# Down projection of tiles 1 to 7 by seven block products instead of eight, in an attention and gated-MLP layer

### What is the reference?

```python
x = _layernorm(x + attn(x, W_qkv, W_out))          # 16 heads of 64, rotary, window 128
gate = jnp.einsum('bsd,hd->bsh', x, w_gate / 127)  # hidden 3072
up   = jnp.einsum('bsd,hd->bsh', x, w_up / 127)
h    = silu(gate) * up
x = _layernorm(x + jnp.einsum('bsh,dh->bsd', h, w_down / 127))
```

### Which lines change?

The product of h (512 tokens by 3072) with the down weights (3072 by 1024) is cut in two along the tokens (rows w = 0, 1 against 2, 3), along the hidden dimension (12 chunks of 128 each) and along the output features. For tiles 1 to 7 the eight products of such blocks become seven, of combined blocks, each done for two rows: fourteen products of 12 matmuls, where there were eight blocks of 24. The combinations of the weights are made once, during tile 1: four replace the blocks in `wd`, three are written to a DRAM buffer and streamed in for tiles 1 to 6 (fifteen loads of 512 KB each time: nine through the ring of the gate and up weights, six laid into idle parts of the input and y buffers; one set of three serves two products) and, from buffers that have come free, for tile 7. The combinations of h are made on VectorE, part of them among the gate and up products and part in the attention stage. Each product is added to its output row by VectorE, or first accumulated in its PSUM bank on top of the product before; a bank is taken up again when that row's addition has read it. Attention of row 1 is turned into a second buffer, y is kept in f16 instead of bf16, and the order of additions, stores and loads around is changed to match. Tile 0 keeps the eight blocks.

```diff
+SEQ = [(2, 0), (6, 0), (1, 0), (5, 0), (3, 0), (4, 0), (7, 0), (7, 1), (2, 1), (6, 1), (5, 1), (1, 1), (3, 1), (4, 1)]
+TAIL = [(6, 0), (2, 0), (1, 0), (5, 0), (3, 0), (7, 0), (4, 0), (7, 1), (6, 1), (2, 1), (1, 1), (5, 1), (3, 1), (4, 1)]
+TARGET = {1: (1, 1, -1), 2: (0, 1, -1), 3: (0, 1, 1), 4: (0, 0, 1), 5: (1, 1, 1), 6: (1, 0, -1), 7: (1, 0, 1)}
+FORMS_NEEDED = {(6, 0): 4, (1, 0): 4, (3, 0): 5, (1, 1): 6, (6, 1): 7, (3, 1): 8}
...
+def product_bank(k, i):
+    m, pair = order_of(k)[i]
+    if k == NK - 1:
+        return 7 if m in (2, 5, 7) or (m, pair) == (4, 1) else 6
+    return 7 if m in (2, 5) or (m, pair) == (7, 0) else 6
...
+        def h_form(k, m, pair):
+            if m == 2:
+                return h4[:, 0:KC, pair, :]
+            if m == 4:
+                return h4[:, KC:HC, pair, :]
+            if m == 7:
+                return h4[:, KC:HC, pair + 2, :]
+            if m == 5:
+                return h4[:, 0:KC, pair + 2, :]
+            if pair == 1:
+                return {1: h4[:, 0:KC, 0, :], 6: h4[:, 0:KC, 2, :], 3: h4[:, KC:HC, 0, :]}[m]
+            if m == 3:
+                return by_chunk(yfb[:, 2048:3584])
+            return by_chunk(qkb[:, 0:1536] if m == 6 else qkb[:, 1536:3072])
...
+            def product(k, i, c0=0, c1=KC):
+                m, pair = order_of(k)[i]
+                t, tail, n = k + 2, k == NK - 1, 14 * k
+                ringed, laid = RING_OF.get((m, pair)), ASIDE.get((m, pair))
+                if c0 == 0:
+                    if (m, pair) in FORMS_NEEDED:
+                        e.wait_ge(G["hform"], 8 * k + FORMS_NEEDED[m, pair])
+                    if m == 5:
+                        e.wait_ge(G["hsum"], KC * (k + 1))
+                    if k == 0 and i == 0:
+                        e.wait_ge(G["wform"], 24)
+                    if tail:
+                        if i >= 2:
+                            e.wait_ge(G["m_ad"], n + i - 1)
+                        if m in (6, 3):
+                            e.wait_ge(G[f"tail{m}"], 48)
+                    elif i in (8, 9):
+                        e.wait_ge(G["r1"], 8 * t + i - 7)
+                    elif i >= 2:
+                        e.wait_ge(G["m_ad"], n + {2: 2, 3: 1, 4: 3, 5: 5, 6: 4, 7: 6, 10: 9, 11: 10, 12: 12, 13: 13}[i])
+                for c in range(c0, c1):
+                    if m not in (3, 6, 7):
+                        x, half = {1: (c, 0), 2: (c, 1), 4: (KC + c, 0), 5: (KC + c, 1)}[m]
+                        rhs = wd3[:, x, 512 * half:512 * half + 512]
+                    elif tail and m != 7:
+                        rhs = tail_home[m][:, 512 * c:512 * c + 512]
+                    elif laid is not None and not tail:
+                        if c % 4 == 0:
+                            e.wait_ge(G[f"aside{c // 4}"], 16 * (2 * k + laid + 1))
+                        rhs = aside[c // 4][:, 512 * (c % 4):512 * (c % 4) + 512]
+                    else:
+                        r = stream_slot(t, c // 4 if tail else 3 * ringed + c // 4)
+                        if c % 4 == 0:
+                            e.wait_ge(gu_ld[r % 3], 16 * (r // 3 - 3))
+                        rhs = gu[r % 3][:, 512 * (c % 4):512 * (c % 4) + 512]
+                    mm = e.matmul(out=bank(product_bank(k, i)), lhsT=h_form(k, m, pair)[:, c, :], rhs=rhs,
+                                  start=(c == 0 and m in (2, 6, 7)), stop=(c == KC - 1), skip_group_check=True)
+                    if c in (3, 7) and (m, pair) in IN_RING and not tail:
+                        mm.then_inc(G["used"], 1)
+                if c1 == KC:
+                    mm.then_inc(G["m_mm"], 1)
...
+                    if t > 1:
+                        k = t - 2
+                        if p == 0:
+                            product(k, 0)
+                        scores(t, 2 * p + 1)
+                        if p == 0:
+                            product(k, 1)
+                        elif p == 1:
+                            product(k, 2)
+                            product(k, 3, 0, 6)
+                        elif p == 2:
+                            product(k, 3, 6, KC)
+                            product(k, 4)
+                        elif p == 3:
+                            product(k, 5)
+                            product(k, 6)
+                        elif p == 4:
+                            product(k, 7)
+                            outp(t, 0)
+                        elif p == 5:
+                            product(k, 8)
+                            product(k, 9)
+                            product(k, 10)
+                        elif p == 6 and t < NT - 1:
+                            product(k, 11)
+                            outp(t, 1, (0,))
+                            product(k, 12)
+                            outp(t, 1, (1,))
+                        elif p == 6:
+                            outp(t, 1, (0,))
+                            product(k, 11)
+                            outp(t, 1, (1,))
+                        elif t < NT - 1:
+                            product(k, 13)
+                            outp(t, 2)
+                        else:
+                            product(k, 12)
+                            outp(t, 2)
+                        continue
...
+            def sum_h(t, hc):
+                e.wait_ge(G["h"], 24 * t + hc + 1)
+                e.tensor_tensor(out=h_sb[:, hc * TILE + 256:(hc + 1) * TILE],
+                                in0=h_sb[:, hc * TILE + 256:(hc + 1) * TILE],
+                                in1=h_sb[:, hc * TILE:hc * TILE + 256], op=ALU.add).then_inc(G["hsum"], 1)
...
+            def form_1(k, pair, nth, c0=0, c1=KC):
+                if c0 == 0 and pair == 0:
+                    e.wait_ge(G["qk_mm"], 16 * min(k + 3, NT))
+                if pair == 1:
+                    e.wait_ge(G["m_mm"], 14 * k + order_of(k).index((2, 0)) + 1)
+                    e.wait_ge(G["hform"], 8 * k + nth - 1)
+                e.wait_ge(G["hsum"], KC * k + c1)
+                e.tensor_tensor(out=h_form(k, 1, pair)[:, c0:c1, :], in0=h4[:, c0:c1, pair + 2, :],
+                                in1=h4[:, KC + c0:KC + c1, pair + 2, :], op=ALU.subtract).then_inc(G["hform"], 1)
...
+            def form_6(k, pair, nth, c0=0, c1=KC):
+                if pair == 1:
+                    e.wait_ge(G["m_mm"], 14 * k + order_of(k).index((5, 0)) + 1)
+                e.wait_ge(G["hform"], 8 * k + nth - 1)
+                e.tensor_tensor(out=h_form(k, 6, pair)[:, c0:c1, :], in0=h4[:, c0:c1, pair, :],
+                                in1=h_form(k, 1, pair)[:, c0:c1, :], op=ALU.subtract).then_inc(G["hform"], 1)
...
+            def form_3(k, pair, nth):
+                if pair == 1:
+                    e.wait_ge(G["m_mm"], 14 * k + order_of(k).index((4, 0)) + 1)
+                e.wait_ge(G["hform"], 8 * k + nth - 1)
+                e.tensor_tensor(out=h_form(k, 3, pair), in0=h4[:, KC:HC, pair, :],
+                                in1=h_form(k, 1, pair), op=ALU.subtract).then_inc(G["hform"], 1)
...
+            def form_w(n):
+                c, step = 2 * (n // 4), n % 4
+                w11, w12 = wd3[:, c:c + 2, 0:512], wd3[:, c:c + 2, 512:1024]
+                w21, w22 = wd3[:, KC + c:KC + c + 2, 0:512], wd3[:, KC + c:KC + c + 2, 512:1024]
+                if n == 0:
+                    e.wait_ge(G["form_st"], 16 * 9)
+                if step == 0:
+                    e.tensor_tensor(out=w21, in0=w21, in1=w22, op=ALU.subtract).then_inc(G["wform"], 1)
+                elif step == 1:
+                    e.tensor_tensor(out=w12, in0=w11, in1=w12, op=ALU.subtract).then_inc(G["wform"], 1)
+                elif step == 2:
+                    e.wait_ge(G["wform"], n)
+                    e.tensor_tensor(out=w11, in0=w11, in1=w22, op=ALU.add).then_inc(G["wform"], 1)
+                else:
+                    e.wait_ge(G["wform"], n)
+                    e.tensor_tensor(out=w22, in0=w11, in1=w12, op=ALU.subtract).then_inc(G["wform"], 1)
...
+            def add(k, i):
+                m, pair = order_of(k)[i]
+                part, half, sign = TARGET[m]
+                w, tail, n = pair + 2 * part, k == NK - 1, 14 * k + i
+                row, hs = row_buf(k, w), slice(half * 512, (half + 1) * 512)
+                among = same_target(k, i)
+                if not tail and (m, pair) in ((2, 0), (6, 0), (7, 1), (2, 1)):
+                    e.wait_ge(row_st(w), {0: 32 + 32 * k, 1: 48 + 32 * k, 2: 16 * k, 3: 32 + 16 * k}[w])
+                if tail and (m, pair) in ((2, 0), (7, 1)):
+                    e.wait_ge(row_st(w), 32 + 32 * k if w == 0 else 32 + 16 * k)
+                e.wait_ge(G["m_mm"], n + 1)
+                if among[0] < i:
+                    e.wait_ge(G["m_ad"], 14 * k + among[0] + 1)
+                kept = w == 1 and k == NK - 2
+                if kept:
+                    e.wait_ge(G["y1"], 1)
```

(172 more changed lines are left out.)

419 lines of the change are left out of this document (297 added, 122 removed).

### Where does the old version spend its time?

How to read it: one execution, slowest core, us unless ns; L and a number is a source line. 1 busy time by engine, 2 the same in 40 slices (tenths; PEclk the granted TensorE clock), 3 DMA queues, 4 the chain that set the end, 5 groups by cost and what they waited for, 6 DMA issues and landing times.

```text
span 1556.0 us, 24118 instructions; the slowest of 8 cores (1551.5 to 1556.0 us)
## 1 busy us (share of the span) xinstructions
PE 1524.3 (98%) x8888; PEld 725.9 (47%) x8888; DVE 623.9 (40%) x1041; ACT 462.8 (30%) x679; POOL 213.5 (14%) x398
## 2 busy tenths in 40 slices
PE   6899999999999999999999999999999999999998
PEld 2444445444454444544445444454445444455444
DVE  0663127423364323632247322572326623266213
ACT  1542233322333223332233322433224322233110
POOL 7002120011101111011110121101111011100100
PEclk9999999999999999999999999999999999999999
DMA  9998985498856989379883898748987489783911
GB/s 150 203 195 157 159 128 111 87 174 155 141 97 97 173 154 142 79 123 167 151 136 70 144 172 143 122 90 136 173 142 129 86 140 170 123 143 80 166 26 55
DMA packets 126531, 205.68 MB, mean 132 GB/s; under 512 B 56528, under 2 KB 64848, under 8 KB 126416
## 3 DMA queue, kind: packets, MB, share of 16 engines
q0 software_dynamic: 62624, 157.31, 64.4%
q1 hardware_dynamic: 63792, 46.82, 11.9%
HBM read 316.81 MB, written 16.78 MB: 214 GB/s over the span
## 4 chain that ended last, share of the span: by engine, by line
PE 95%; DMA 2%; ACT 1%; DVE 1%; issue 0%; POOL 0%; SPq 0%; DVEq 0%; ACTq 0%; POOLq 0%
PE sc L536 42%; PE dn L421 21%; PE dn L490 7%; PE dn L334 5%; PE pvb L334 5%; PE dn L341 3%; PE pvb L341 2%; PE sc L334 2%; PE sc L382 2%; PE pvb L401 2%; DMA wv<-wv_d 1%; DMA gu<-wgu_d 1%; PE sc L341 1%; DMA rotb<-qraw 0%; ACT wd L666 0%
## 5 line engine op out<-in xcount | busy, mean ns | idle before, releaser
L536 PE MATMUL sc<-y_fm,gu 128*128 128x512 bf16 (+1 forms) x2656 | 585.8, 376 | 1.9 <-DMA gu<-wgu_d 1.5
L536 PEld LDWEIGHTS sc<-y_fm,gu 128*128 128x128 bf16 x2656 | 258.5, 98 | 310.4 <-issue 2.8
L901 DVE TENSOR_TENSOR h_sb<-pt,sc 128x512 bf16<-128x512 bf16 x190 | 130.6, 688 | 622.3 <-PE sc L536 590.0
L421 PE MATMUL dn<-wd,h_sb 128*128 128x512 bf16 x1512 | 337.7, 379 | 0.0
L701 ACT ACTIVATE pt<-sc,consts 128x512 bf16<-128x512 f32 x190 | 130.6, 688 | 321.2 <-PE sc L536 321.1
L421 PEld LDWEIGHTS dn<-wd,h_sb 128*128 128x128 bf16 x1512 | 142.6, 98 | 169.7
L666 ACT ACTIVATE pt<-sc,consts 128x1024 f16<-128x1024 f32 x112 | 129.7, 1201 | 214.9 <-PE sc L382 214.9
L1044 POOL DMA_DIRECT2D gu<-wgu_d x165 | 87.7, 531 | 612.0 <-PE sc L536 571.9
L490 PE MATMUL dn<-wo,attn_fm 128*128 128x512 f16 x496 | 112.1, 379 | 0.0
L862 DVE SCALAR_TENSOR_TENSOR r<-dn,consts,y_tm 128x512 f32<-128x512 f32 x62 | 46.6, 751 | 107.7 <-PE dn L421 107.7
L805 DVE TENSOR_TENSOR pt<-pt,mask 128x1024 f16<-128x1024 f16 x112 | 74.6, 686 | 22.8 <-ACT pt L666 21.3
(11 more groups left out here) (167 smaller groups left out, 1160.4 us busy)
## 6 DMA issues: line engine op xcount, KB each, us to landing
gu<-wgu_d POOLq DMA_DIRECT2D x165, 512.0 KB, 6.8
qk<-wqk_d POOLq DMA_DIRECT2D x96, 256.0 KB, 7.4
out_tm<-r SPq DMA_DIRECT2D x31, 512.0 KB, 3.5
rotb<-qraw SPq DMA_DIRECT2D x224, 64.0 KB, 5.6
xt<-x_tm POOLq DMA_DIRECT2D x30, 256.0 KB, 6.1
x<-x_fm POOLq DMA_DIRECT2D x14, 512.0 KB, 13.0
wd<-wgu_d POOLq DMA_DIRECT2D x12, 512.0 KB, 70.3
wd<-wd_d POOLq DMA_DIRECT2D x24, 256.0 KB, 10.8
```

The costliest lines, as they stand in the source:

```text
L421: mm = e.matmul(out=bank(D_BANK[p]), lhsT=h_sb[:, hc * TILE + w * 128:hc * TILE + (w + 1) * 128], rhs=wd[:, hc * 1024 + half * 512:hc * 10 ...
L536: mm = e.matmul(out=bank(b0 + part)[:, w0 * 128:w1 * 128], lhsT=wt[:, part * 1024 + dc * 128:part * 1024 + (dc + 1) * 128], rhs=y_fm[:, dc ...
L901: e.tensor_tensor(out=h_sb[:, hc * TILE:(hc + 1) * TILE], in0=a_sb[hc % 2], in1=bank(gu_bank(t, hc) + 1), op=ALU.mult).then_inc(G["h"], 1)
```

### How fast was the old version?

| what | value |
|---|---|
| time, median of 3 runs | 1557.55 us (1557.47 to 1558.98) |
| span of the profiled execution | 1556.0 us (cores 1551.5 to 1556.0) |
| PE busy | 1524.3 us, 98% of the span |
| DVE / ACT / POOL busy | 623.9 (40%) / 462.8 (30%) / 213.5 us (14%) |
| chain that ended last | PE 95%, DMA 2% |
| down projection, matmuls of 512 columns (L421) | 1512 |
| DMA moved / read from HBM | 205.68 MB / 316.81 MB |
| queue q0 (POOL's) / q1 (SP's), share of 16 DMA engines | 64.4% / 11.9% |

### What happened to the run time?

Change in run time: +0.86%.

The changed kernel is slower: a ratio of 1.0086 to the kernel before, 95% interval 1.0054 to 1.0118. Its six executions took 1564.09 to 1595.79 us (median 1585.22 us), those of before mostly 1557.5 to 1559.0 us. Over all cores of the executions compared, the median core took 1558.7 us, before 1556.0 us. Forecast were 1531 us and a gain.

A forecast was written before the change was run, and what follows sets the result against it. TensorE was taken to bound the kernel: 1557.5 us less 37.0 us of matmuls plus 10 us back from VectorE stalls and the tail gave 1530.5 us. Predicted 1531 us, range 1519 to 1552.

The forecast's parts named there:

- 1531 us and a gain: Whole kernel: predicted 1531 us, range 1519 to 1552; faster 0.82, within 0.2% 0.05, slower 0.13.
- 168 matmuls instead of 192, 37 us off TensorE: Down products of seven tiles: 24 matmuls fewer in each, 5.29 us each time, 37.0 us less on TensorE.
- About 10 us back through VectorE: Attention stages: added evictions (4.5 us) and sums (4.1 us) stall TensorE 1.5 us in six tiles, 1 us in tail.
- 5.3 less 1.5 us: Each of six tiles: the attention stage shrinks by 5.3 us, about 1.5 us of TensorE stall comes back.
- 27 us were forecast: Whole kernel: 37.0 us less on TensorE, with 10 us back through VectorE's stalls and the tail.
- DMA is unlikely to matter, since the streamed weights are already bf16: Attention stages: fifteen more 512 KB loads per tile, 7.9 MB, thought unlikely to slow it, as bf16 reads half the bytes.
- its strongest rival: Attention stages: streamed loads need 55 us where 29 us idle, up to 26 us lost per tile, near 1680 us; called unlikely.

### Why was the prediction wrong?

The main cause of the slowdown is DMA that comes late, not arithmetic. With all streamed loads taken out in tiles 1 to 6 and the x and gate loads back at the start of the attention stage, the same fourteen products, additions and sums ran at 0.9888 of the kernel before. With the loads in their new places and streams of a sixteenth of the bytes the ratio was 0.998, with everything 1.0086. Of 1558 us that is 17 us gained underneath, 16 us lost by the streamed bytes, and 14 us lost between the last two steps, by the moved loads and by the fifteen small loads per tile that were left, which were not separated. For the median over all cores of the executions compared the same parts are 19.5 us gained and 16.2 and 6.0 us lost: the other 8 us of the 14 appear only in the slowest core. TensorE's waits for turns (a turn is a DMA transpose of attention or of y, on SP's queue) went the same way: 115.2 us over the eight cores with everything, 82.0 us with a sixteenth of the bytes, 10.2 us with neither streams nor moved loads, and 2.8 us before.

**168 matmuls instead of 192, 37 us off TensorE.** Right in kind, and a little too much: two products of 12 took 5.34 us, one block of 24 had taken 5.29 us. Without streams, and with the loads at their old places, TensorE's busy time fell by 30.0 us (1524.3 to 1494.3).

**About 10 us back through VectorE.** Nearly right in kind and size, and not the main cause. The forecast was 1.5 us in each of six tiles and 1 us in the tail. Without streams TensorE waited 9.6 to 11.7 us per core for additions, about what was forecast, though unevenly, and a tile from the first gate and up product to the next took 186.4 us (488.51 to 674.92) where it had taken 189.85 us (488.05 to 677.90): 3.4 us gained, where the forecast was 5.3 less 1.5 us. With the streams these waits were 15.7 us per core on average, and most of the difference goes with DMA again: a row's first addition waited for the late store of the row before in its buffer (33.8 us over the eight cores, nothing with a sixteenth of the streamed bytes). Cutting VectorE's four sums per attention stage to a twelfth brought no gain with the streams on (1.0117).

What the sum missed here is some 10 us, in two places, without streams. Tile 1, where three weight combinations are stored, ended 3.2 us later (301.40 against 298.19); there TensorE waited 2.5 us for a turn that took 12.02 us to land. The last stretch lost its gain: from the first gate and up product of the tile before the last to the end of the last tile's gate and up products took 263.5 us against 261.3 us, so 7.5 us went there, with VectorE's sums and additions in the chain. Hence 17 us gained, where 27 us were forecast.

**DMA is unlikely to matter, since the streamed weights are already bf16.** This is the step that failed: the sum has no term for DMA at all. The prediction had priced DMA as its strongest rival, 55 us of transfers where 29 us were idle, and set it aside. That asked only whether the bytes fit into the idle share of the DMA engines. They did, just, and the loss was far below that rival's price (up to 26 us in each of six tiles, against some 30 us for streams and moved loads together): the DMA share of an attention stage rose from 0.65 to 0.88 in a quiet tile, and that stage took 75.17 us, where the like stretch of before (407.00 to 484.59 us) took 77.59 us. But a share is no latency. The turns on SP's queue, whose traffic did not change (46.8 MB), landed after a median of 7.8 us instead of 4.2 us, and up to 26.46 us, while GpSimd's queue had 213.94 instead of 157.31 MB to move. With a sixteenth of the streamed bytes the median for attention was 5.2 us on the same core. The Trainium skill (DMA: Bandwidth & Descriptors, section "Issuing engines are not separate DMA queues") says that DMAs started by different engines run on the same 16 DMA engines and interleave; the traces agree, by these landings on SP's queue with the load on GpSimd's.

**What the prediction did not look at: the loads that lost their place.** The diff lays streamed weights into the x buffer and into the gate and up ring, so the next tile's x is issued behind the tenth and the first gate weights behind the thirteenth of the stage's fourteen products, instead of at its start. That was in the diff and was not priced at all. With a sixteenth of the streamed bytes, one core still waited 17.0 us for a single turn next to these five loads; with no streams and the loads at the start the longest such wait was 3.2 us on any core. And in the kernel before, issuing only these loads late made it 1.0088 times as long, there through a residual row that landed 28.49 us after its issue, and not through the turns. So the moved loads are enough to cost such a time; that they are what delays the turns in the changed kernel is likely, but no run shows it by itself.

**The slowest core sets the time.** A turn of 20 us and more hits some cores in an execution, not all: four of eight in the changed kernel, and with a sixteenth of the streamed bytes one, when seven cores took 1538 to 1550 us and that one 1562 us. The prediction reasoned with rows of one core, as if all were alike. That is not the whole loss, though: the median core, too, gained nothing (1558.7 us against 1556.0 us before).

**A stall costs more than its length.** In the 16 us of one late turn TensorE did 0.98 us of work; its granted clock was 0.67 in them and 0.93 over the next 22 us, and the first 16 matmuls took 5.01 us instead of 3.45 us. On the slowest core 37 us less matmul time and 39 us more idle time would have turned the 1556.0 us of before into 1558 us; it took 1572.2 us, and its mean granted clock was 0.988 instead of 0.998.

What stays open: why the same loads and turns mostly land in under 10 us and now and then need 25 us and more. It is not the bytes that this core moves at the time. While the late turn was out in the kernel with a sixteenth of the streamed bytes, the DMA engines were busy and moved 12 to 53 GB/s for some 8 us (632 to 676 us in 40 slices: share in tenths, then GB/s):

```profile
DMA  0918874928999999999999990169899999940000
GB/s 0 410 67 30 160 156 187 302 7 67 109 107 167 162 151 195 207 87 67 53 19 24 39 34 12 20 102 234 172 227 186 183 202 186 184 41 0 0 0 0
```

Such spells (a DMA share of 0.85 and more at 70 GB/s or less over 4 us, from 225 to 1481 us) are in the profile of no core of the kernel before, and in the changed kernel on just the four cores with turns of 20 us and more. They are also on four cores of the kernel with no streams and the loads at their old places, where TensorE waited little for them. So neither the streams nor the moved loads are needed for a spell; what starts one was not found, and traffic of the other cores was not ruled out. Each kernel has one profiled execution, so how often they come is not known.

Whether the streams alone, with the x and gate loads at their old places, would let the change win was not tried, since the streams lie in those buffers.

### What carries over to other kernels?

When a change borrows an idle buffer, price the load that has to wait for it: list what used to be issued early and now comes late, and what small transfer (a transposing turn, a residual row) shares the engines at that time. A free share of DMA time is not slack; compare the landing times of the small transfers with the moment at which they are needed. On several cores, the tail of a landing time counts, not its median.

### What was not expected of the hardware?

- A DMA transpose with a median of about 4 us to landing before, and of 5 to 10 us with the change, took 26.5, 28.4 and 37.3 us at its worst in three of the kernels with the change, next to five to seven ordinary loads, while the DMA engines were busy all the time; the loads themselves were slow too (three gate loads issued at 650 us had a median of 19.4 us, against 6.9 us over the whole kernel). Busy did not mean moving: 101 GB/s at a share of 1.21 around one such transpose, 204 GB/s at 0.88 in a quiet stage.
- Copies of 512 KB from DRAM to DRAM were far more harmful than loads of the same size from DRAM: fifteen per tile made the kernel before 1.1241 times as long and raised the median landing of the attention turns to 19.3 us on one core, where fifteen loads of 512 KB per tile went with 7.8 us in the changed kernel.
